# Ternary 3x3 convolution on group-normalised images: a new order of the work per image, the statistics on ScalarE alone, and a new order of the first loads

**Profiler page.** How to read it: one execution, slowest core, us unless ns; L and a number is a source line. 1 busy time by engine, 2 the same in 40 slices (tenths; PEclk the granted TensorE clock), 3 DMA queues, 4 the chain that set the end, 5 groups by cost and what they waited for, 6 DMA issues and landing times. The chain is left out here.

```text
span 557.6 us, 9188 instructions
## 1 busy us (share of the span) xinstructions
PE 527.6 (95%) x3175; PEld 304.8 (55%) x3175; DVE 534.0 (96%) x478; ACT 474.7 (85%) x451; POOL 151.5 (27%) x138
## 2 busy tenths in 40 slices
PE   1896999999999999999999999999999999999995
PEld 0553555555555555555555555555555555555552
DVE  4897999999999999999999999999999999999985
ACT  2868899989899989889998988999898999989850
POOL 2212332223332222333222233322323332232320
PEclk9998999999999999999999999999999999999998
DMA  8437799999999999999999999999999999998776
GB/s 295 208 116 172 257 283 280 276 291 259 293 324 282 279 313 250 370 295 288 288 274 284 324 274 304 294 285 313 304 290 275 297 314 281 258 303 209 194 203 249
DMA packets 27960, 152.63 MB, mean 274 GB/s; under 512 B 3488, under 2 KB 3488, under 8 KB 27936
## 3 DMA queue, kind: packets, MB, share of 16 engines
q1 hardware_dynamic: 18576, 102.77, 48.6%
q0 software_dynamic: 8784, 48.98, 44.6%
q10 hardware_dynamic: 576, 0.59, 0.3%
HBM read 100.94 MB, written 51.38 MB: 273 GB/s over the span
## 5 line engine op out<-in xcount | busy, mean ns | idle before, releaser
L860 PE MATMUL odd_rows<-parts,w_lhsT 128*128 128x392 f16 (+1 forms) x1536 | 268.5, 326 | 4.1 <-ACT d_sb L423 0.9
L860 PE MATMUL even_rows<-parts,w_lhsT 128*128 128x392 f16 (+1 forms) x1536 | 264.6, 328 | 4.3 <-DVE parts L678 3.7
L860 PEld LDWEIGHTS even_rows<-parts,w_lhsT 128*128 128x128 f16 x1536 | 149.5, 97 | 109.4 <-DVE parts L678 4.5
L678 DVE SCALAR_TENSOR_TENSOR parts<-plane,norm_scale,parts 128x1568 f16<-128x1568 f32 x111 | 204.8, 1846 | 2.9 <-ACT parts L432 2.9
L860 PEld LDWEIGHTS odd_rows<-parts,w_lhsT 128*128 128x128 f16 x1536 | 145.4, 98 | 111.9 <-issue 19.6
L432 ACT ACTIVATE parts<-plane,norm_scale 128x1568 f16<-128x1568 f32 x111 | 177.4, 1598 | 26.0 <-issue 13.1
L346 POOL TENSOR_TENSOR plane<-x 128x756 f32<-128x756 f32 x64 | 94.4, 1475 | 359.7 <-DVE parts L678 331.8
L471 ACT ACTIVATE junk<-x,negmean 128x3136 f16<-128x3136 f32 x32 | 92.6, 2894 | 0.1
L380 POOL DMA_DIRECT2D y<-in_x_dram x61 | 54.2, 988 | 27.1 <-DVE y L694 25.5
L694 DVE SCALAR_TENSOR_TENSOR y<-even_rows,out_scale,d_sb 128x1568 f32<-128x1568 f32 x31 | 57.3, 1847 | 0.1
L694 DVE SCALAR_TENSOR_TENSOR y<-odd_rows,out_scale,c_sb 128x1568 f32<-128x1568 f32 x31 | 57.3, 1847 | 0.0
(11 more groups left out here) (69 smaller groups left out, 135.4 us busy)
## 6 DMA issues: line engine op xcount, KB each, us to landing
x<-in_x_dram SPq DMA_DIRECT2D x64, 784.0 KB, 11.2
out_dram<-y SPq DMA_DIRECT2D x63, 784.0 KB, 5.7
y<-in_x_dram POOLq DMA_DIRECT2D x61, 784.0 KB, 12.1
out_dram<-y SPq DMA_DIRECT2D x2, 392.0 KB, 4.6
y<-in_L_conv_weight_dram ACTq DMA_DIRECT2D x1, 576.0 KB, 6.6
wp_sb<-in_L_conv_Wp_dram ACTq DMA_DIRECT2D x1, 0.5 KB, 7.4
wn_sb<-in_L_conv_Wn_dram ACTq DMA_DIRECT2D x1, 0.5 KB, 8.1
bias_sb<-in_L_conv_bias_dram ACTq DMA_DIRECT2D x1, 0.5 KB, 7.8
```

Source lines behind the costliest of these rows:

```text
L678: nc.vector.scalar_tensor_tensor(part(img, j, LO), plane_of(img, j)[:], norm_scale[:, b_slice(img)], part(img, j, HI), ALU.mult, ALU.subtr ...
L860: ins = nc.tensor.matmul(product_ps(odd, b, b + 1)[:, 0, r0 - b * BANK_ROWS:r1 - b * BANK_ROWS, :], w_lhsT[:, prod, kh, :], part(img, prod ...
```

**Timings so far.**

| | before |
|---|---|
| time, median of 3 | 560.13 us (559.73 to 560.17) |
| the profiled execution's own time | 559.25 us |
| its span | 557.6 us |
| VectorE (DVE) busy | 534.0 us, 96% |
| TensorE (PE) busy | 527.6 us, 95% |
| ScalarE (ACT) busy | 474.7 us, 85% |
| GpSimd (POOL) busy | 151.5 us, 27% |
| one sum of squares on ScalarE | 2.894 us |
| moved by DMA | 152.63 MB, 274 GB/s |

**Task.**

```python
def _quantize(weight, Wp, Wn):
    max_val = jnp.max(jnp.abs(weight))
    safe_max = jnp.where(max_val > 0, max_val, jnp.ones_like(max_val))
    w_norm = jnp.where(max_val > 0, weight / safe_max, weight)
    delta = THRESHOLD * jnp.max(jnp.abs(w_norm))          # THRESHOLD = 0.05
    tern = jnp.where(w_norm > delta, 1.0, jnp.where(w_norm < -delta, -1.0, 0.0)).astype(weight.dtype)
    return jnp.where(tern > 0, Wp[0] * tern, jnp.where(tern < 0, Wn[0] * tern, tern))

def _gn(v, G=32, eps=1e-05):
    B_, C_, H_, W_ = v.shape
    g = v.reshape(B_, G, C_ // G, H_, W_)
    m = jnp.mean(g, axis=(2, 3, 4), keepdims=True)
    s = jnp.var(g, axis=(2, 3, 4), keepdims=True)
    return ((g - m) / jnp.sqrt(s + eps)).reshape(v.shape)

wq = _quantize(weight, Wp, Wn)                            # (128, 128, 3, 3)
out = jax.lax.conv_general_dilated(_gn(x), wq, window_strides=(1, 1), padding=((1, 1), (1, 1)),
                                   dimension_numbers=('NCHW', 'OIHW', 'NCHW'))
return x + out + bias[None, :, None, None]                # Wp = Wn = 1 here
```

**Change tried.**

- `root` on ScalarE reads the variance's matmul twice (`neg_var` and the square root); VectorE's `variance` is gone, and the operations of the Newton step are spread over VectorE's list and written as scalar_tensor_tensor.
- Plane C and the sum of an image are made three slots ahead, not two. The sum of squares is taken before `copy_d`, and `centre` is an image later. The statistics columns move from the last bank of `odd_ps` to that of `even_ps`, and their matmul to the start of the slot. The special third slot is gone.
- At the start the queue of ScalarE loads the second half of image 0, the weights follow the first half on the queue of SyncE, and VectorE takes plane C of image 0 before the weights' maximum. `output_scales` comes earlier, and the sum of image 1 stays behind the ternary weights.
- `eps_sb` and `neg_eps_sb` are one-column constants.

```diff
+        var_ps = even_ps[:, STATS_BANK + VAR_COL:STATS_BANK + VAR_COL + 1]
+        mean_ps = even_ps[:, STATS_BANK + MEAN_COL:STATS_BANK + MEAN_COL + 1]
+        stats_ps = even_ps[:, STATS_BANK + VAR_COL:STATS_BANK + MEAN_COL + 1]
...
-                                if p == 0 and img is far:
-                                    sp.wait_ge(w_loaded, 16)
                                 load(img, 0, first=img is nxt)
-                                load(img, 1, first=img is nxt)
+                                if p == 0 and img is nxt:
+                                    sp.dma_start(w_raw, weight.rearrange("o i h w -> o (i h w)")).then_inc(w_loaded, 16)
+                                else:
...
-                def first_half_b(img, now):
+                def first_half_b(img, now, third):
                     pool.wait_ge(x_loaded[img.buf], img.turn * 32 + 32)
                     wait(pool, lo_ready[B], img.count())
                     if now:
                         wait(pool, product_done[A], now.half(1, 1, 1))
-                        if now.j:
-                            pool.wait_ge(lo_ready[C], img.count(plus=1))
+                        if now.j == 0:
+                            pool.wait_ge(plane_ready[A], img.count(plus=1))
+                        elif third:
+                            pool.wait_ge(sum_ready, third.count(plus=1))
+                        else:
+                            pool.wait_ge(plane_ready[A], img.count(plus=1))
                     else:
-                        pool.wait_ge(var_ready, img.count(plus=1))
+                        pool.wait_ge(std_ready, img.count(plus=1))
...
-            act.dma_start(w_raw, weight.rearrange("o i h w -> o (i h w)")).then_inc(w_loaded, 16)
+            act.dma_start(x_sb[0][:, ROWS:, :].rearrange("p h w -> p (h w)"), x_dram[0][:, 2 * COLS:]).then_inc(x_loaded[0], 16)
             act.dma_start(wp_sb[:], wp.rearrange("(a b) -> a b", a=1).broadcast_to([P, 1])).then_inc(scalars_loaded, 16)
             act.dma_start(wn_sb[:], wn.rearrange("(a b) -> a b", a=1).broadcast_to([P, 1])).then_inc(scalars_loaded, 16)
...
-                    act.wait_ge(var_ready, img.count(plus=1))
-                    nc.scalar.activation(std[:, b_slice(img)], neg_var[:, b_slice(img)], ACT.Sqrt,
-                                         scale=-1.0).then_inc(std_ready, 1)
+                    act.wait_ge(var_summed, img.count(plus=1))
+                    b = b_slice(img)
+                    nc.scalar.activation(neg_var[:, b], var_ps, ACT.Identity, bias=neg_eps_sb[:],
+                                         scale=VAR_SCALE).then_inc(var_ready, 1)
+                    nc.scalar.activation(std[:, b], var_ps, ACT.Sqrt, bias=eps_sb[:],
+                                         scale=-VAR_SCALE).then_inc(std_ready, 1)
 
                 def emit(prev, now, nxt, far):
                     first_slot, second_slot = not now and not prev, now and not prev
-                    third_slot = prev and prev.j == 0
                     if first_slot:
                         take_mean(nxt)
                         sum_squares(nxt)
@@ -493,46 +503,34 @@
                         sum_squares(nxt)
                         make_hi(now, A)
                         copy_c(now)
+                        make_hi(now, B)
                         root(nxt)
-                        make_hi(now, B)
+                        take_mean(far)
                         copy_d(now)
                         centre(nxt)
                         make_hi(nxt, C)
                         make_hi(nxt, D)
-                        edges(nxt)
-                    elif third_slot:
-                        take_mean(nxt)
-                        sum_squares(nxt)
-                        copy_c(now)
-                        make_hi(now, A)
-                        root(nxt)
-                        make_hi(now, B)
-                        copy_d(now)
-                        centre(nxt)
-                        make_hi(nxt, C)
-                        take_mean(far)
-                        centre(far)
-                        make_hi(nxt, D)
+                        sum_squares(far)
                         edges(nxt)
                         make_hi(nxt, A)
-                        sum_squares(far)
                     elif now:
-                        make_hi(now, B)
-                        copy_c(now)
                         if nxt:
                             root(nxt)
                         if far:
                             take_mean(far)
-                            centre(far)
+                        if nxt:
+                            centre(nxt)
+                        make_hi(now, B)
+                        copy_c(now)
                         if nxt:
                             make_hi(nxt, C)
+                        if far:
+                            sum_squares(far)
                         copy_d(now)
                         if nxt:
                             make_hi(nxt, D)
                             edges(nxt)
                             make_hi(nxt, A)
-                        if far:
...
@@ -645,12 +646,6 @@
                     nc.vector.tensor_tensor(plane[A][:, :, 1:], odd[:, :, 1:], odd[:, :, 0:PAIRS - 1],
                                             ALU.subtract).then_inc(plane_ready[A], 1)
 
-                def variance(img):
-                    dve.wait_ge(var_summed, img.count(plus=1))
-                    by = (NORM_SCALE / 2) ** -2
-                    nc.vector.tensor_scalar(neg_var[:, b_slice(img)], var_ps, by, -EPS * by,
-                                            ALU.mult, ALU.add).then_inc(var_ready, 1)
-
                 def first_rstd(img):
                     b = b_slice(img)
                     dve.wait_ge(std_ready, img.count(plus=1))
@@ -659,14 +654,15 @@
                 def newton_factor(img):
                     b = b_slice(img)
                     dve.wait_ge(rstd_ready, img.count(plus=1))
-                    nc.vector.tensor_scalar(newton[:, b], rstd0[:, b], rstd0[:, b], neg_var[:, b],
-                                            ALU.mult, ALU.mult).then_inc(newton_ready, 1)
+                    dve.wait_ge(var_ready, img.count(plus=1))
+                    nc.vector.scalar_tensor_tensor(newton[:, b], neg_var[:, b], rstd0[:, b], rstd0[:, b],
+                                                   ALU.mult, ALU.mult).then_inc(newton_ready, 1)
 
                 def scale_of_x(img):
                     b = b_slice(img)
                     dve.wait_ge(newton_ready, img.count(plus=1))
-                    nc.vector.tensor_scalar(norm_scale[:, b], newton[:, b], 3.0, rstd0[:, b],
-                                            ALU.add, ALU.mult).then_inc(scale_of_x_ready, 1)
+                    nc.vector.scalar_tensor_tensor(norm_scale[:, b], newton[:, b], 3.0, rstd0[:, b],
+                                                   ALU.add, ALU.mult).then_inc(scale_of_x_ready, 1)
...
@@ -722,54 +719,50 @@
                     nc.vector.scalar_tensor_tensor(columns_of(y_sb[img.buf], b0, b1, odd), product_ps(odd, b0, b1), out_scale[:, p, 0:1], other[:, b0:b1],
                                                    ALU.mult, ALU.add).then_inc(done, 1)
 
-                def emit(prev, now, nxt, far):
+                def emit(prev, now, nxt, far, third):
                     first_slot, second_slot = not now and not prev, now and not prev
-                    third_slot = prev and prev.j == 0
                     if first_slot:
-                        if p == 0:
-                            local_max()
                         make_first_c(nxt, 0)
                         make_first_c(nxt, 1)
                         if p == 0:
+                            local_max()
+                            output_scales()
+                        make_first_d(nxt, 0)
+                        if p == 0:
                             ternary_weights()
                         make_c(far)
-                        make_first_d(nxt, 0)
-                        variance(nxt)
+                        make_first_d(nxt, 1)
                         turned_weights((C, D))
                         rstd_of_x(nxt)
-                        make_first_d(nxt, 1)
                         make_first_lo(nxt)
                     elif second_slot:
+                        make_a(now)
                         make_lo(now, D)
-                        make_a(now)
                         turned_weights((A, B))
-                        if p == 0:
-                            output_scales()
-                        variance(nxt)
                         make_lo(now, A)
+                        make_c(far)
+                        make_lo(now, B)
                         make_d(nxt)
-                        rstd_of_x(nxt)
-                        make_lo(now, B)
+                        first_rstd(nxt)
+                        make_a(nxt)
+                        newton_factor(nxt)
```

(97 more changed lines are left out.)

7 lines of the change are left out of this document (2 added, 5 removed).

**Effect.** The kernel now needs 1.4% less time.

The changed kernel takes 551.25 us (median of 4 runs, 550.21 to 554.33) against 559.93 us; the ratio is 0.9858, 95% interval 0.9823 to 0.9894. Timed again beside the experiments it took 550.86 us (549.87 to 552.86) against 558.92 us, ratio 0.9869 (0.9848 to 0.989). The gain is 8 to 9 us, by the ratios 1.3 to 1.4%.

The account below looks back on a forecast made before the run. VectorE was taken to set the pace at 16.32 us an image, with TensorE the next limit at 15.95 to 16.0 us. Savings of 9.5 + 3.3 - 1.5 = 11.3 us gave 549 us, range 543 to 556 us.

Parts of the forecast that it names:

- The small operations: VectorE, every image: three dependent one-column operations, 0.63 us, should cost about 0.25 us when spread between large operations.
- The limit of the middle: Middle images: VectorE falls to about 15.9 us, TensorE limits at 15.95 to 16.0 us; 9.5 us saved over some 29 images.
- The counter-case: ScalarE, each image: squares before the second product's copy stall it to 16.5 us, about 564 us in all; slower 0.07.
- The special slot: Second image's slot: VectorE's waits of 0.93 and 2.38 us for late statistics end, giving back about 3.3 us.
- The start: Kernel start: second image's sum (1.78 us) moved, ScalarE's first conversion later, partly repaid by image 0's earlier load; 1.5 us lost.

**Why the prediction was right, and by which terms.**

Forecast were 549 us and a range of 543 to 556 us; the kernel takes 551.25 us. The main cause is the one named: three small dependent operations on VectorE, which was gapless before, no longer wait for one another. With only these put back together, the kernel took 557.77 us against 550.86 us beside it, and the kernel before 558.92 us: 6.9 of the 8.1 us gained.

- **The small operations.** The forecast cut them from 0.63 to about 0.25 us an image. They cost 0.27 us after the change, and 0.53 us when put together in their new form. With the variance's 0.07 us gone as well, VectorE's work is 15.89 us an image instead of 16.32: this interval, with VectorE waiting for nothing but a few hundredths at the turn of the loop, was measured once the copy of D's product stood ahead of the squares.
- **The limit of the middle.** The forecast took TensorE's own work, 15.95 to 16.0 us, as the new limit and 9.5 us as the gain. The mean is 16.03 us and the gain 8.3 us. That the two limits are so near is luck: TensorE's own work is 15.87 us, and it is not what limits. Three of four images take 15.93 us on TensorE, and this is a closed chain of TensorE and ScalarE: product C, copy of its result, conversion, squares (2.9 us), copy of D's product, product B, statistics, product C. By the starts its links add up to 15.93 us, and with two of VectorE's small operations left out, so that the scale of x is written 3.5 us before the conversion starts, these images kept their 15.93 us, so VectorE has no part in it. Taking the squares out of the chain, by moving the copy ahead of them, brought 15.89 us, VectorE's own work, and some 5 us (4.3 us of them in the traced images). In the fourth image the turn of the loop holds VectorE up by 0.22 us, the scale of x is late, and TensorE takes 16.27 us. With TensorE's matmuls lightened by 0.65 us an image, the mean of four images fell by only 0.08 us: VectorE's 15.89 us lie just below.
- **The counter-case.** The forecast feared the squares ahead of the copy of D's product, which TensorE waits for, and put the image at 16.5 us and the time at 564 us. This is the wait that acts, in every image, but it closes at 15.93 us and, with the turn of the loop, at 16.27 us. The forecast had it as a rival and left it out of the sum.
- **The special slot.** 3.3 us were forecast for its two waits. A kernel with the old start, the copy ahead of the squares, 13 warm-up matmuls and a first product of 4.32 us (before: 4.49 us) reached the second odd output at 59.79 us, before it was 63.17 us: 3.4 us. It is the balance of an interval between the first two odd outputs that is 5.1 us shorter (16.62 instead of 21.73 us) and a first odd output that comes 1.7 us later, since work moved ahead of it.
- **The start.** 1.5 us were forecast as lost. With the whole old start put back the kernel took 548.97 us, 1.9 us less; between two traces with an equally long first product it is 2.5 us. The forecast laid a part to the second image's sum, which stood at the same place of VectorE's list before. The first product started at 20.71 us before and at 23.7 or 24.04 us after; at 22.92 us with only the loads put back, at 22.65 us with only plane D's second half and the output scales put back (and the copy of D's product ahead of the squares), and at 21.34 us with the whole old start.
- **The end, which the forecast left out.** Before, product B was finished some 1.35 us before VectorE read it (the next product starts at 290.35 us, the odd output at 291.70 us); now it is 0.2 to 0.5 us (304.72 and 304.93, 288.45 and 288.92 us). In the last images VectorE has less to do and catches up by that lead: its last full interval was 1.33 us under the usual one before and is 0.20 us under it now. The last two long intervals of odd outputs were 14.99 and 12.01 us before and are 15.87 and 12.28 us now: 1.15 us lost.

In the shorter of the two traces of the changed kernel the terms are 8.3 us in the middle, 1.45 us up to the second odd output (special slot and start together) and 1.15 us lost at the end: 8.6 us up to the last odd output (551.53 to 542.94 us), against 11.3 us forecast. Of the 2.7 us between them 1.2 us lie in the middle, 0.35 us before it and 1.15 us in the end that was missing.

**What to carry to other kernels.**

When an engine is gapless, look at its smallest instructions: a string of dependent one-column operations costs the waits between them, and large operations of other images put between them hide these. Then add up the chains that run round two or more engines, link by link from the starts in the trace; one that adds up to the whole interval is a limit, though each engine by itself seems to have room. A long operation that nobody needs soon (here the squares) must not stand ahead of a short one that another engine waits for. Take a little work from each engine in turn, and release a result early as a test of whether a chain goes through it. Where several limits lie close together, as 15.87, 15.89 and 15.93 us here, lightening one only uncovers the next.

**What was unexpected in the hardware.**

A one-column operation of VectorE can be held up for most of a microsecond by GpSimd. In the first slot of the changed kernel:

```profile
20.12 1.47 POOL L350 TENSOR_TENSOR plane<-x 128x756 f32<-128x756 f32 x1 [16.43 <-ACT std L488]
...
20.57 1.03 DVE L658 SCALAR_TENSOR_TENSOR newton<-neg_var,rstd 128x1 f32<-128x1 f32 x1
```

and in the kernel before, with the other form of the operation:

```profile
17.06 1.48 POOL L346 TENSOR_TENSOR plane<-x 128x756 f32<-128x756 f32 x1 [13.37 <-DVE neg_var L651]
...
17.94 0.27 DVE L662 TENSOR_SCALAR newton<-rstd,neg_var 128x1 f32<-128x1 f32 x1
```

The Newton factor, 0.21 us elsewhere, took 1.03 us and ended at 21.60 us, with GpSimd's difference (21.59 us). With the start of the kernel before put back whole it took 0.87 us, and 1.41 us with only plane D's second half and the output scales put back and the copy of D's product ahead of the squares, each time to the end of GpSimd's operation. The form before, with one tensor and pointers to columns, passed in 0.27 us while GpSimd was at work (17.94 to 18.21 us, within 17.06 to 18.54 us). The Trainium skill ("SBUF — State Buffer", section "Who interferes with whom") says that a VectorE instruction with two inputs in SBUF contends with a GpSimd instruction that reads SBUF; these rows agree. With the two later Newton operations left out, the first odd output came 1.4 us earlier. That GpSimd's start was the whole reason was not tried.

The second finding is that the rate of the first product differs between executions of the same kernel: 24 matmuls took 6.99 us in one and 4.09 us in another, after the same idle time of 1.93 us, while the granted clock read 1.00 in both. With twelve warm-up matmuls instead of six TensorE idled 1.25 us, the product took 4.09 us, and the runs scattered over 0.6 us instead of 3 us. That the scatter comes from this rate fits these numbers, but only the profiled executions show the rate, and it isn't the only thing that varies: of the 4.5 us between the two profiled executions of the changed kernel, 1.9 us lie behind the last odd output, where the last stores landed 5.7 or 3.8 us after their issue.
